# Constants of the third attention made during the MLP before it, and the second attention's moments in two parts

**Trace summary.** The page is one execution under the profiler, slowest core; times in us unless marked ns, Lnnn a source line. Parts: engine busy times, 40 slices in busy tenths (PEclk is TensorE's granted clock), DMA queues, the critical chain, the costliest instruction groups (busy, mean ns, idle before and its releaser), DMA issues. The chain is left out here.

```text
span 3495.9 us, 71042 instructions
## 1 busy us (share of the span) xinstructions
PE 3108.1 (89%) x26346; PEld 2538.7 (73%) x26346; DVE 2199.0 (63%) x4256; ACT 1692.6 (48%) x3084; POOL 803.5 (23%) x654
## 2 busy tenths in 40 slices
PE   7899999997998979899999698699999999982786
PEld 5777877776897879777777587576777676762676
DVE  4565755665666756567777466566666665658564
ACT  3344434443553445445554354566666665651453
POOL 1222112211112201212222112212121222221443
PEclk8999999998999989999999899899999999995898
DMA  4000000000100000100000101100000000003442
GB/s 157 10 6 6 6 3 6 6 6 23 30 23 15 0 26 0 68 1 0 0 0 0 32 24 31 40 1 0 0 0 0 0 0 0 0 13 112 114 113 51
DMA packets 64656, 80.66 MB, mean 23 GB/s; under 512 B 9666, under 2 KB 56514, under 8 KB 64308
## 3 DMA queue, kind: packets, MB, share of 16 engines
q1 hardware_dynamic: 58436, 71.13, 6.7%
q0 software_dynamic: 6144, 8.52, 1.3%
HBM read 66.80 MB, written 12.85 MB: 23 GB/s over the span
## 5 line engine op out<-in xcount | busy, mean ns | idle before, releaser
L856 POOL TENSOR_TENSOR L0a_prob<-L0a_prob 128x1024 f32<-128x1024 f32 x48 | 117.4, 2446 | 570.5 <-PE L0a_o L1214 570.5
L958 ACT ACTIVATE L0a_prob<-L0a_st 128x512 f32<-128x512 f32 x256 | 138.8, 597 | 201.6 <-PE L0a_st L1181 174.9
L862 POOL TENSOR_TENSOR L3a_shift<-L3a_neg,L3a_mx 128x256 fp32r<-128x256 f32 x128 | 95.7, 747 | 556.2 <-DVE L3a_mx L1439 554.2
L958 ACT ACTIVATE L3a_prob<-L3a_st 128x512 f32<-128x512 f32 x256 | 138.8, 597 | 128.6 <-PE L3a_st L1181 128.6
L1439 DVE TENSOR_REDUCE L0a_mx<-L0a_s 128x2 f32<-128x512 f32 x256 | 164.3, 683 | 39.1 <-PE L0a_s L1157 37.2
L1758 ACT ACTIVATE L2a_prob<-L2a_st 128x512 f32<-128x512 f32 x256 | 132.3, 604 | 116.0 <-PE L2a_st L1798 116.0
L1429 DVE SCALAR_TENSOR_TENSOR L3a_qk_lo<-raw,cols_sb,L3a_qk_hi 128x256 fp32r<-128x256 f32 x256 | 156.4, 650 | 36.5 <-ACT L3a_qk_hi L949 36.5
L1439 DVE TENSOR_REDUCE L3a_mx<-L3a_s 128x2 f32<-128x512 f32 x256 | 163.7, 679 | 18.2 <-PE L3a_s L1157 18.1
L2035 DVE TENSOR_REDUCE L2a_mx<-L2a_s 128x2 fp32r<-128x512 f32 x256 | 163.5, 681 | 15.1 <-PE L2a_s L1798 15.0
L1378 DVE RECIPROCAL L0a_rsum<-L0a_sum 128x256 f32<-128x256 f32 x16 | 28.1, 1758 | 197.8 <-PE L0a_sum L1229 176.2
L1378 DVE RECIPROCAL L3a_rsum<-L3a_sum 128x256 f32<-128x256 f32 x16 | 28.1, 1758 | 174.3 <-PE L3a_sum L1229 155.4
(11 more groups left out here) (611 smaller groups left out, 11502.2 us busy)
## 6 DMA issues: line engine op xcount, KB each, us to landing
raw<-in_moe_w SPq DMA_DIRECT2D x16, 1024.0 KB, 6.2
x_sb<-in_x SPq DMA_DIRECT2D x1, 4096.0 KB, 25.5
L0a_gate<-gate_rows SPq DMA_DIRECT2D x32, 128.0 KB, 3.9
L0m_gate<-gate_rows SPq DMA_DIRECT2D x32, 128.0 KB, 3.8
L2a_gates<-gate_rows SPq DMA_DIRECT2D x2, 2048.0 KB, 12.2
L2m_gate<-gate_rows SPq DMA_DIRECT2D x32, 128.0 KB, 3.8
out_x<-x_sb SPq DMA_DIRECT2D x1, 4096.0 KB, 17.9
token_rows<-x_sb SPq DMA_DIRECT2D x1, 4096.0 KB, 29.7
```

Of the source, the lines that this page charges most:

```text
L856: nc.gpsimd.tensor_tensor(both[:, :, :, 0:N], both[:, :, :, 0:N], both[:, :, :, N:2 * N], ALU.add).then_inc(halves_done, 1)
L862: nc.gpsimd.tensor_tensor(shift[:, u % 4, :, :, :], neg64[:].unsqueeze(1).unsqueeze(1).to_broadcast([P, 2, TT, 64]), mx[:, u % 2, :, :].un ...
L958: A(prob[:, u % 4, h, :], st_ps[u % 2][h][:], ACT.Exp, scale=64 ** -0.5).then_inc(p_done, 1)
```

**Old kernel.**

| what | value |
|---|---|
| median of 3 runs | 3499.11 us |
| profiled execution: own time, span | 3497.69 us, 3495.9 us |
| PE busy (TensorE matmul) | 3108.1 us, 89% |
| DVE busy (VectorE) | 2199.0 us, 63% |
| ACT busy (ScalarE) | 1692.6 us, 48% |
| POOL busy (GpSimd) | 803.5 us, 23% |
| PE busy, 1459 to 1487 us | 11.93 of 28.00 us, granted clock 0.70 |
| PE busy, 1200 to 1300 us | 80.29 of 100.00 us, granted clock 0.90 |

**Computes.**

```python
# second block (L1)
def rmsnorm(x, w):
    return x * jax.lax.rsqrt(jnp.mean(x * x, axis=-1, keepdims=True) + EPS) * w
h = film(rmsnorm(x, norm1_w), cond, film1_w, film1_b)
q, k, v = h @ q_w + q_b, h @ k_w + k_b, h @ v_w + v_b
x = x + softmax(q @ k.T * D**-0.5) @ v @ proj_w + proj_b
x = x + gelu(film(rmsnorm(x, norm2_w), ...) @ mlp_w1 + mlp_b1) @ mlp_w2 + mlp_b2
# third block (L2), attention
qkv = (x @ qkv_w).reshape(b, n, 3, H, D)
scores = jnp.einsum('bhnd,bhmd->bhnm', q, k) * scale
scores = jnp.where(node_mask[:, None, None, :], scores, -jnp.inf)
attn = jax.nn.softmax(scores, axis=-1)
out = jnp.einsum('bhnm,bhmd->bhnd', attn, v).transpose(0, 2, 1, 3).reshape(b, n, c)
return out @ proj_w + proj_b
```

**Modification.**

1. In L1a, `moments` is cut after the two `bn_stats`. The rest (two `bn_aggr`, a square and a sum) is `mean_square`. In step i the order is now modulate(i+2), moments(i+3), x_low(i+2), mean_square(i+3), o_low(i); it was modulate, x_low, o_low, then all of moments(i+3).
2. L2a's weights (7 DMAs, 7 high and 7 low parts), masks, zeroed tiles and small constants are made in L1m by `heads16_ahead`. Its tiles and semaphores live from L1m to the end of L2a. SyncE issues the DMAs after those of L1m. GpSimd does its share after step 0 of L1m; it now also clears `masks` and `v`, which VectorE did in L2a. ScalarE and VectorE do theirs in the last step of L1m, after the last of the hidden slices: ScalarE after its loop, VectorE before it waits for the down projection. L2a then has none of this and none of the waits for it.
3. L1m doesn't allocate `y`, `y2` and `y_bias`, which it doesn't use.

```diff
@@ head256, VectorE
                 for tt in range(TT):
                     V.bn_stats(stats[:, tt, :], tile(j * TT + tt)).then_inc(stats_done, 1)
+
+            def mean_square(j):
+
                 for tt in range(TT):
                     dve.wait_ge(stats_done, TT * j + tt + 1)
...
                 if more2:
                     modulate(i + 2, False)
-                    x_low(i + 2)
-                o_low(i)
                 if more3:
                     moments(i + 3, False)
+                if more2:
+                    x_low(i + 2)
+                if more3:
+                    mean_square(i + 3)
+                o_low(i)
...
@@ new function
+def heads16_ahead(nc, t, g, sem):
+    nm, U = "L2a", 4
+    g["ahead"] = ExitStack()
+    sb = lambda n, s, d=F32: g["ahead"].enter_context(nc.sbuf_tensor(n, s, d))
+    MASK_HIGH, MASK_LOW = float(2 ** 100), float(2 ** 77)
+    stage = sb("L2a_stage", [P, 3072])
+    wq, wk = ([sb(f"L2a_{n}{j}", [P, KD, 16, 32], F32R) for j in range(2)] for n in ("wq", "wk"))
+    wv = [sb(f"L2a_wv{j}", [P, KD, 16, 16], F32R) for j in range(2)]
+    wo = [sb(f"L2a_wo{j}", [P, U, D], F32R) for j in range(2)]
+    spread, sum_sel = sb("L2a_spread", [P, U * P], F32R), sb("L2a_sum_sel", [P, 32])
+    spread32 = sb("L2a_spread32", [P, U * P])
+    aug_sel, aug, neg_r = sb("L2a_aug_sel", [P, P], F32R), sb("L2a_aug", [P, 512], F32R), sb("L2a_neg_r", [P, P], F32R)
+    mask_u8, masks = sb("L2a_mask_u8", [P, B, N], U8), sb("L2a_masks", [P, B, N])
+    v, mx = sb("L2a_v", [P, TT, 16, 32]), sb("L2a_mx", [P, 2, TT, P], F32R)
+    y_bias = sb("L2a_y_bias", [P, D])
+    landed = [sem(f"L2a_landed{n}") for n in range(7)]
+    w_hi, w_lo, made, zeroed, const_in = (sem(f"L2a_{x}") for x in ("w_hi", "w_lo", "made", "zeroed", "const_in"))
+    padded = lambda w, k: w[:, k, :, 1:17]
+    wide = lambda a, b: stage[:, a:b]
+    pieces = []
+    for n, (name, w) in enumerate((("_wq", wq), ("_wk", wk))):
+        for k in range(KD):
+            at = 256 * (2 * n + k)
+            flat = wide(at, at + 256)
+            pieces.append((t[nm + name][k * P:(k + 1) * P, :], flat, flat.rearrange("p (h d) -> p h d", d=16),
+                           padded(w[0], k), padded(w[1], k)))
+    for k in range(KD):
+        flat = wide(1024 + 512 * k, 1536 + 512 * k)
+        pieces.append((t[nm + "_wv"][k * P:(k + 1) * P, :], flat, flat.rearrange("p (h d) -> p h d", d=32)[:, :, 0:16],
+                       wv[0][:, k, :, :], wv[1][:, k, :, :]))
+    flat = wide(2048, 3072).rearrange("p (c n) -> p c n", n=D)
+    pieces.append((t[nm + "_wo"].rearrange("(c p) n -> p c n", p=P), flat, flat, wo[0][:], wo[1][:]))
+    def sync_share(sp):
+        for n, (src, dst, _, _, _) in enumerate(pieces):
+            sp.dma_start(dst, src).then_inc(landed[n], 16)
+        for at in (0, 64):
+            sp.dma_start(mask_u8[at:at + 1, :, :], t["mask"].bitcast(U8).partition_broadcast(1)).then_inc(const_in, 16)
+        sp.dma_start(y_bias[:], t["L2_cond_proj_b"].partition_broadcast(P)).then_inc(const_in, 16)
+        sp.wait_ge(zeroed, 1)
+        for u in range(U):
+            sp.dma_start(spread32[32 * u:32 * u + 4, :], t["spread_L2a"][4 * u:4 * u + 4, :]).then_inc(const_in, 16)
+    def gpsimd_share(pool):
+        G = nc.gpsimd
+        G.memset(spread32[:], 0.0).then_inc(zeroed, 1)
+        for tile in (wq[0], wq[1], wk[0], wk[1], aug_sel, aug, mx):
+            G.memset(tile[:].bitcast(F32), 0.0).then_inc(made, 1)
+        G.memset(masks[:], 0.0).then_inc(made, 1)
+        G.memset(v[:], 0.0).then_inc(made, 1)
+        pool.wait_ge(made, 9)
+        G.memset(masks[32:33, :, :], 1.0).then_inc(made, 1)
+        pool.wait_ge(made, 10)
+        G.memset(v[:, :, :, 16:17], 1.0).then_inc(made, 1)
+        pool.wait_ge(made, 11)
+        G.memset(aug[0:1, 0:N].bitcast(F32), 1.0).then_inc(made, 1)
+        pool.wait_ge(made, 12)
+        each = lambda row, c: aug_sel[row:row + 1, :].rearrange("o (h d) -> o h d", d=32)[:, :, c:c + 1].bitcast(F32)
+        for n, (row, c) in enumerate(((0, 17), (64, 17), (32, 0))):
+            G.memset(each(row, c), 1.0).then_inc(made, 1)
+            pool.wait_ge(made, 13 + n)
+        G.tensor_copy(neg_r[:], g["neg_ident"][:]).then_inc(made, 1)
+        G.tensor_copy(sum_sel[:, 0:4], g["ident"][:].rearrange("p (h d) -> p h d", d=32)[:, :, 16]).then_inc(made, 1)
+        G.tensor_copy(sum_sel[:, 4:32], g["ident"][:, 16:17].to_broadcast([P, 28])).then_inc(made, 1)
+        pool.wait_ge(made, 18)
+    def scalar_share(act, m):
+        A = nc.scalar.activation
+        if m < MC:
+            return
+        act.wait_ge(made, 9)
+        for n, (_, _, src, hi, lo) in enumerate(pieces):
+            act.wait_ge(landed[n], 16)
+            A(hi, src, ACT.Copy).then_inc(w_hi, 1)
+        act.wait_ge(const_in, 16 * 7)
+        A(masks[64:65, :, :], mask_u8[64:65, :, :], ACT.Copy, bias=-MASK_LOW, scale=MASK_LOW).then_inc(w_hi, 1)
+        A(spread[:], spread32[:], ACT.Copy).then_inc(w_hi, 1)
+        act.wait_ge(w_hi, 9)
+    def vector_share(dve, m):
+        V = nc.vector
+        if m < MC:
+            return
+        for n, (_, _, src, hi, lo) in enumerate(pieces):
+            dve.wait_ge(w_hi, n + 1)
+            V.tensor_tensor(lo, src, hi.bitcast(F32), ALU.subtract).then_inc(w_lo, 1)
+        dve.wait_ge(made, 9)
+        dve.wait_ge(const_in, 16 * 7)
+        V.tensor_scalar(masks[0:1, :, :], mask_u8[0:1, :, :], 1.0, MASK_HIGH, ALU.subtract, ALU.mult).then_inc(w_lo, 1)
+        dve.wait_ge(w_lo, 8)
+    g["h16"] = (wq, wk, wv, wo, spread, sum_sel, aug_sel, aug, neg_r, masks, v, mx, y_bias)
+    return sync_share, gpsimd_share, scalar_share, vector_share
...
@@ heads16: the same lines go from its sync, gpsimd, scalar and vector streams
             transposes(0)
-            pe.wait_ge(made, 16)
-            pe.wait_ge(w_lo, 4)
             pe.wait_ge(xlo_done, 1)
             pe.wait_ge(aug_done, 1)
...
-            V.memset(masks[:], 0.0).then_inc(cleared, 1)
-            V.memset(v[:], 0.0).then_inc(cleared, 1)
             x_low(0)
...
@@ mlp
-        y, y2 = sb("y", [P, T4, D]), sb("y2", [P, T4, D])
-        gate, y_bias = sb("gate", [P, BB, 2, D]), sb("y_bias", [P, D])
+        y, y2 = sb("y", [P, T4, D]) if gated else None, sb("y2", [P, T4, D]) if late else None
+        gate, y_bias = sb("gate", [P, BB, 2, D]), sb("y_bias", [P, D]) if late else None
...
+            if ahead:
+                ahead[0](sp)
...
             body(0, True, True)
+            if ahead:
+                ahead[1](pool)
             with pool.Fori(1, IT - 1) as i:
                 body(i, False, True)
...
             body(IT - 1, False)
+            if ahead:
+                ahead[2](act, MC)
...
                 if more:
                     modulate(i + 1)
+                elif ahead:
+                    ahead[3](dve, MC)
                 dve.wait_ge(down_done, i + 1)
...
-                  ("L1m", lambda: mlp(nc, t, g, "L1m", "rms", 1e-6)),
+                  ("L1m", lambda: mlp(nc, t, g, "L1m", "rms", 1e-6, heads16_ahead(nc, t, g, sem))),
```

More of the change, by code:

```diff
@@ L659, in body @@
                     modulate(i + 2, False)
-                    x_low(i + 2)
-                o_low(i)
                 if more3:
                     moments(i + 3, False)
+                if more2:
[3 more added lines that the diff above has]
+                o_low(i)
             moments(0, True)
+            mean_square(0)
             for c in range(KD):
@@ L675, in _ @@
                     moments(1, False)
+                    mean_square(1)
             qk_low(0, 0)
@@ L679, in _ @@
             moments(2, False)
+            mean_square(2)
             x_low(1)
@@ L1574, in heads16 @@
 def heads16(nc, t, g):
     nm, U, PIECES, EPS, VW = "L2a", 4, 2, 1e-5, 512
-    MASK_HIGH, MASK_LOW = float(2 ** 100), float(2 ** 77)
     with semaphores(nc, g, nm) as sem, ExitStack() as ctx:
@@ L1586, in heads16 @@
         v_ps, xt_ps, over_ps, y_ps = ring[1], ring[2], ring[1:3], ring[3]
[L1588 to L1595, removed]
+        wq, wk, wv, wo, spread, sum_sel, aug_sel, aug, neg_r, masks, v, mx, y_bias = g["h16"]
         xn = sb("xn", [P, TT, D])
@@ L1598, in heads16 @@
         qk_hi, qk_lo = sb("qk_hi", [P, U, 512], F32R), sb("qk_lo", [P, U, 512], F32R)
-        v = sb("v", [P, TT, 16, 32])
-        mx = sb("mx", [P, 2, TT, P], F32R)
         prob = sb("prob", [P, 4, 512])
@@ L1606, in heads16 @@
         stats, mv, ve, rstd = sb("stats", [P, TT, 6]), sb("mv", [P, TT, 2]), sb("ve", [P, TT]), sb("rstd", [P, TT])
[L1607 to L1611, removed]
+        gates = sb("gates", [P, 2, B, D])
         xn_done, ln_done, xhi_done, xlo_done, aug_done = (sem(x) for x in ("xn", "ln", "xhi", "xlo", "aug"))
@@ L1620, in heads16 @@
         gate_in, passed, passed_dve = sem("gate_in"), sem("passed"), sem("passed_dve")
[L1622 to L1636, removed]
         block = ctx.enter_context(nc.Block())
@@ L1640, in _ @@
         def _(sp):
```

(13 more changed lines are left out.)

**Effect.** Run time went down by 0.52%.

The changed kernel takes 3479.41 us (median of 5 runs, 3476.05 to 3482.82) against 3496.8 us before (5 runs, 3495.74 to 3499.93): ratio 0.9948, 95% interval 0.9934 to 0.9963. That is 17.4 us, or 0.5%, faster, and less than the forecast 25 us. (The 3499.11 us named above for the kernel before are the median of three of its five runs.) The profiled execution took 3478.79 us, with a span of 3476.7 us.

A forecast was written before the change was run, and what follows sets the result against it. TensorE (busy 89%) was taken to bound the kernel. Gains of 11.7 us (L2a's start), 2 (clock) and 13 (L1a), less 1 (GpSimd's share), made 26 us off 3499.1: 3474 us predicted, range 3465 to 3485.

The forecast's parts named there:

- may delay one reciprocal root: a loss of 0 to 2 us: L1m: GpSimd's moved share, some 18 us, nearly fills one MLP step and may delay one reciprocal root, costing 0 to 2 us.
- about 1.0 us in each of some 13 steps, 13 us: L1a: earlier VectorE maxima remove TensorE's waits of 0.67 + 0.52 = 1.2 us a step, about 1.0 us net, 13 us.
- because VectorE becomes nearly as long: L1a: the reason given for lowering the gain per step from 1.2 us to about 1.0 us.
- 11.7 us earlier: Start of L2a: of TensorE's 13.14 us wait only the token split remains, so q and k start 11.7 us earlier.
- 1 to 3 us more: Start of L2a: granted clock is 0.70 around the gap; a shorter gap should give back 1 to 3 us more.
- The strongest way to a slower end: L1a's inserted moments delay the low part of o (+18 us), L1m's added work cancels L2a's gain: 3517 us; slower 0.03.

**Why the prediction came out on the right side, and which term was off.**

The forecast was 3474 us with a range of 3465 to 3485, 25 us below the 3499.1 us then known; measured were 3479.4 us, 17.4 us below 3496.8. That the time fell in the range is partly luck: the loop of the second attention gave 4 us more than its term, the moved work cost 11 us more than its term, the clock gave 2 us less than its term, and the kernel before was itself 2.3 us faster with all its runs than the forecast took it.

**The main cause of the outcome.** The second attention's loop (L1a) got 17.3 us shorter, 190.2 to 172.9 us. With the reordering alone, and no constants moved, the kernel took 3477.5 us against 3495.5: the whole measured gain. With the constants moved alone its median was 3495.4 us, no gain, though its runs spread from 3487.5 to 3502.9 us. In the profile of the changed kernel the move does gain 11.5 us at the start of the third attention (L2a, 502.7 to 491.2 us), and loses 11.9 us in the MLP into which it puts the work (L1m, 207.4 to 219.3 us).

**The step that failed: "may delay one reciprocal root: a loss of 0 to 2 us".** The memsets and constants moved to GpSimd (18 us expected, 15.4 us measured) were costed as time on an engine that rests, with its own next task as the only one to suffer. The next reciprocal root was on time: VectorE waited 1.2 us for it, as in every step. What suffered was VectorE itself. Its scaling of the tokens (one tensor in, from on-chip memory to on-chip memory) started 0.06 us after GpSimd's bias add, and GpSimd ran from this straight into the memsets. One scaling of 0.34 us took 11.95 us, the second 3.67 us, the four 16.19 us instead of 3.28. TensorE waited 10.1 us for them, and then worked at a granted clock of 0.88 from 1285 to 1300 us, where it had 1.00 in that place before; its busy time in L1m rose by 1.9 us. Two runs show that the held scalings are the cause. With GpSimd's share started after the scalings they took 3.28 us again and the kernel 3467.3 us; with the share left in place and a wait after each memset they took 6.05 us and the kernel 3469.3 us, both against 3495.5 us before. The amount of work on GpSimd was the same in both. Not shown is why the hold varies: in two profiles with the constants moved alone the longest scaling took 4.72 and 3.83 us, not 11.95. A trace of the kernel before had a sign: in the steps read there four scalings took 3.27 to 3.28 us where four times the median of 0.343 is 1.4 us, and the longest took 2.495 us, about as long as the GpSimd bias add of 2.40 us beside it. That row shows that a GpSimd instruction can hold a scaling; that a run of eleven can hold one throughout, it doesn't show.

**L1a, "about 1.0 us in each of some 13 steps, 13 us".** The mechanism was right: VectorE's moments stood between the low part of o and the next maxima, and TensorE waited for what hung on the maxima. Its size was off. The step went from 11.06 to 9.66 us, 1.40 us. TensorE lost every wait in the loop: it was busy 74.57 of 80.00 us before and 70.00 of 70.00 after. The waits that the profile lists for TensorE and its weight loads in the kernel before made 1.2 us a step, but they count from the modelled end of the last matmul. These are the starts, in one step of the kernel before:

```profile
1219.17 0.28 PE L459 MATMUL L1a_y_ps<-L1a_w_lo,L1a_o 128*128 128x256 f32 x1
1219.42 0.99 PE L514 MATMUL L1a_pt_ps<-ident_sb,L1a_prob 128*128 128x128 f32 x4
1220.17 0.36 PE L457 MATMUL L1a_qk_ps<-L1a_xt,L1a_w_hi 128*128 128x256 f32 x1
...
1221.55 0.28 PE L459 MATMUL L1a_qk_ps<-L1a_xt,L1a_w_hi 128*128 128x256 f32 x1
1222.49 0.63 PE L469 MATMUL L1a_y_ps<-ident_sb,L1a_xn 128*128 128x128 f32 x4 [0.66 <-DVE x_sb L640]
```

By starts, which come every 0.12 us when nothing waits, it was more: 0.94 us from the last matmul to the transposes of x (1221.55 to 1222.49), 0.25 us before the transposes of the probabilities (1219.17 to 1219.42), and 0.75 us for these four (to 1220.17), where four of the same size took 0.39 us. Above the normal pace that is 0.82 + 0.13 + 0.36 = 1.3 us. The deduction "because VectorE becomes nearly as long" had no ground; after the change VectorE kept waits of 0.7 to 1.0 us for ScalarE in each step. Both halves of the edit count: with the order changed but the moments in one piece L1a took 178.2 us, so the order gave 12.0 us and the cut 5.3.

**L2a's start, "11.7 us earlier" and "1 to 3 us more" for the clock.** The first was right: q and k started 11.3 us sooner after the first token copy (14.5 to 3.1 us), and the phase gained 11.5. The clock gave nothing. ScalarE could take up the first three chunks of q and k 3.43 us after their start and then at intervals of 2.30 and 1.66 us before, and 3.39, 2.19 and 1.66 us after. The shorter wait of 1.41 us follows one of 2.70 us at the phase's beginning, which the change leaves there, and the granted clock in the 25 us from 8 us after the start of q and k was 0.86 both times.

**The strongest way to a slower end** that the prediction named joined two things: the low part of o is late, and the moved work shows in full. The first didn't happen (the new order and the cut gained 17.3 us). The second did, almost exactly, in the profile of the changed kernel: 11.9 us lost for 11.5 gained, by a mechanism that was not named.

**What to carry to other kernels.**

An idle engine is not free time if its work can hold up a busy one. Before work is put on GpSimd, look at what VectorE does in that stretch: an operation like the scaling here, with one input, from on-chip memory to on-chip memory, can be held for the whole of an unbroken GpSimd run, so start the run after them, or break it with waits; here this turns 17 us of gain into 26 to 28 us. In a loop bound by one engine, follow its short waits back to the engine that releases them and look for work there that can go into that engine's own waits: 1.4 us of moments, placed in two waits of 0.8 and 0.9 us, took 1.4 us off each step. Read the gain phase by phase, too, as the total hid a loss as large as one of the two gains.

**What the runs showed of the hardware.**

- A VectorE scaling of 128x256 fp32 from on-chip memory to on-chip memory takes 0.34 us alone, and up to 11.95 us when it meets a run of GpSimd instructions: it ended at about 1281.6 us, and the run first paused at 1281.44. It was not slowed in proportion to the work beside it: with a pause after each memset the same four scalings took 6.05 us instead of 16.19. The Trainium skill has this in "SBUF — State Buffer", section "Who interferes with whom": VectorE in a two-port mode and GpSimd share a pair of ports, and whoever issues first has it "for the whole instruction", while the other fully blocks. The trace agrees that it blocks; but here the hold lasted over eleven GpSimd instructions in a row (1269.58 to 1281.44), not one.
- Breaks of about 0.05 us, from a GpSimd wait for its own last memset, were enough to let a scaling through: 2.94 us for the longest instead of 11.95.
- Without such waits the hold is not always the full run. With the constants moved alone, two profiles had 4.72 and 3.83 us for the longest scaling; one profile each of the changed kernel and of the one with uncut moments had 11.94 to 11.95. What lets a scaling through between two memsets of an unbroken run is open.
- Other VectorE work is untouched by the memsets where these were started after the scalings: low parts with both inputs in on-chip memory kept 0.69 us each, modulations read from PSUM 1.90 us for four. The same section of "SBUF — State Buffer" in the Trainium skill states both, that an instruction outside the two-port modes with at most one input in this memory doesn't contend, and that one with two inputs there contends only with GpSimd instructions that read it; the trace agrees. In the same run a GpSimd copy (1285.78 us), which does read this memory, took 0.69 us beside a low part that had started at 1285.71 us; a copy of that size takes 0.20 us elsewhere.
- TensorE's granted clock fell from 1.00 to 0.50 in the wait of 10.1 us, and was 0.88 in mean from 1285 to 1300 us, though TensorE was at work again from 1285.89 us on; over 15 us a clock of 0.88 is 1.8 us of full speed missing, and TensorE's busy time in L1m rose by 1.9 us.
